# Second stage of a two-layer graph network: the residual of the first three groups added onto the output by accumulating transfers

## The edit

The second stage takes x from the output tensor itself, into which the first stage now stores it; the scratch tensor and the second load of x are gone. VectorE's residuals (`residual`, `before_residual`) and GpSimd's last one (`before_add`) are gone too. ScalarE rectifies group 0 and 1 whole (1536 elements a partition) and group 2 graph by graph, and GpSimd issues four transfers that add the rectified tile onto the output in HBM: groups 0 and 1 of 768 KB each, group 2 in two halves of 384 KB. Each waits for the one before it. The last group keeps its residual as it was.

```diff
-def l1_phase(nc, kept, x, x2, adj_t, out):
+def l1_phase(nc, kept, x, adj_t, out):
...
 (SyncE)
-                    sp.dma_start(xin[:], x_g[t + 1]).then_inc(x_loaded, 16)
+                    sp.dma_start(xin[:], out_g[t + 1]).then_inc(x_loaded, 16)
...
-                if t == groups - 1:
-                    wait_front(sp, t - 1)
-                    sp.dma_start(xin[:], x_g[t - 1]).then_inc(x_loaded, 16)
-                if t >= 2:
-                    sp.wait_ge(out_ready, t - 1)
-                    sp.dma_start(out_g[t - 2], xres[:]).then_inc(out_stored, 16)
-                    sp.wait_ge(out_stored, 16 * (t - 1))
-                if 1 <= t < groups - 1:
-                    sp.dma_start(xres[:], x_g[t - 1]).then_inc(xres_loaded, 16)
...
 (ScalarE)
+            def rectify(g):
+                z = zc[g % 2]
+                act.activation(z[:], z[:], ACT.Relu).then_inc(rectified, 1)
+
+            def rectify_before(i):
+                z = zc[(groups - 2) % 2][:, i, :]
+                act.wait_ge(shifted, groups - 2 + i + 1)
+                act.activation(z, z, ACT.Relu).then_inc(rectified, 1)
...
                         act.copy(et_hi[:], et[:]).then_inc(et_hi_ready, 1)
+                        if t >= 2:
+                            act.wait_ge(shifted, t - 1)
+                            rectify(t - 2)
+                    if t == groups - 1 and n_done == G + 1:
+                        for graph in (0, 1):
+                            rectify_before(graph)
+                    if t == groups - 1 and n_done == 2 * G - 1:
+                        rectify_before(2)
                     if t >= 1 and n_done == (G if t < groups - 1 else 2):
                         if t >= 3:
-                            act.wait_ge(out_ready, t - 2)
+                            act.wait_ge(added, 16 * (t - 2))
                         centre(END, t - 1, c[(t - 1) % 2], zc[(t - 1) % 2])
...
 (VectorE)
-                if t >= 2:
-                    residual(t - 2)
                 context_low(t)
...
-                        if i == 1:
-                            residual(t - 2)
-                        else:
-                            before_residual(i - 1)
                         value_out(SELF, i, table)
-                        before_residual(0 if i == 1 else i)
...
 (GpSimd)
                 front_inverse(t)
+                if t >= 2:
+                    add_group(t - 2)
                 for i in range(G):
                     value_low(RIGHT, i, t)
...
+            def add_group(g):
+                pool.wait_ge(rectified, g + 1)
+                if g:
+                    pool.wait_ge(added, 16 * g)
+                pool.dma_start(out_g[g], zc[g % 2][:], accum_op=ALU.add).then_inc(added, 16)
+
+            def add_before(first):
+                two = slice(first, first + 2)
+                pool.wait_ge(rectified, groups - 2 + first + 2)
+                pool.wait_ge(added, 16 * (groups - 2 + first // 2))
+                pool.dma_start(out_g[groups - 2][:, two], zc[(groups - 2) % 2][:, two, :], accum_op=ALU.add).then_inc(added, 16)
...
                 end_inverse(t - 1)
                 lows(0, t)
+                add_group(t - 2)
                 before_affine(0)
                 before_affine(1)
                 lows(1, t)
                 before_affine(2)
                 last_inverse(0)
                 lows(2, t)
+                add_before(0)
                 value_low(LEFT, G - 1, t)
...
                 last_inverse(2)
                 last_add(1)
                 last_inverse(3)
-                before_add()
+                add_before(2)
+                pool.wait_ge(added, 16 * groups)
...
-    x2 = nc.dram_tensor("x2_scratch", list(x.shape), F32, kind="Internal").ap()
+    x2 = out
```

More of the change, by code:

```diff
@@ L983, in _ @@
             values_low(B, LAST, (0, 1, 2))
-def l1_phase(nc, kept, x, x2, adj_t, out):
-    n_graphs, S, H = x2.shape
+def l1_phase(nc, kept, x, adj_t, out):
+    n_graphs, S, H = out.shape
     groups = n_graphs // G
@@ L1021, in l1_phase @@
         xin = kept["xin"]
-        xres = sb("xres", [P, G, H])
         adj_tr = sb("adj_tr", [P, G, S])
@@ L1056, in l1_phase @@
         consts_set = sem("consts_set")
-        x_loaded, xres_loaded, adj_loaded, tail_loaded = sem("x_loaded"), sem("xres_loaded"), sem("adj_loaded"), sem("tail_loaded")
-        x2_stored, out_stored = kept["x2_stored"], kept["out_stored"]
+        x_loaded, adj_loaded, tail_loaded = sem("x_loaded"), sem("adj_loaded"), sem("tail_loaded")
+        x2_stored, added = kept["x2_stored"], kept["added"]
         last_stored, final_stored = kept["last_stored"], kept["final_stored"]
@@ L1071, in l1_phase @@
         ht_hi_ready = sem("ht_hi_ready")
-        scaled, shifted, out_ready = sem("scaled"), sem("shifted"), sem("out_ready")
+        scaled, shifted, rectified = sem("scaled"), sem("shifted"), sem("rectified")
         before_step = sem("before_step")
@@ L1081, in l1_phase @@
         last_relu, last_ready, last_final = sem("last_relu"), sem("last_ready"), sem("last_final")
-        x_g = x2.rearrange("(g b) s h -> g s b h", b=G)
         l0_x_g = x.rearrange("(g b) s h -> g s b h", b=G)
@@ L1173, in iteration @@
                     sp.wait_ge(before_step, 6)
-                    sp.dma_start(x_g[groups - 2], tail_x[:]).then_inc(x2_stored, 16)
+                    sp.dma_start(out_g[groups - 2], tail_x[:]).then_inc(x2_stored, 16)
                     sp.wait_ge(x2_stored, 16 * (groups - 1))
                     sp.dma_start(tail_x[:], l0_x_g[groups - 1]).then_inc(tail_loaded, 16)
-                if t == groups - 1:
-                    wait_front(sp, t - 1)
-                    sp.dma_start(xin[:], x_g[t - 1]).then_inc(x_loaded, 16)
-                if t >= 2:
-                    sp.wait_ge(out_ready, t - 1)
-                    sp.dma_start(out_g[t - 2], xres[:]).then_inc(out_stored, 16)
-                    sp.wait_ge(out_stored, 16 * (t - 1))
-                if 1 <= t < groups - 1:
-                    sp.dma_start(xres[:], x_g[t - 1]).then_inc(xres_loaded, 16)
-            for t in range(groups):
+            for t in range(groups - 1):
                 iteration(t)
-            sp.wait_ge(out_ready, groups - 1)
-            sp.dma_start(out_g[groups - 2][:, 0:G - 1], xin[:, 0:G - 1, :]).then_inc(out_stored, 16)
             for i in range(G - 2):
@@ L1199, in _ @@
                 sp.dma_start(out[(groups - 1) * G + i], tail_x[:, i, :]).then_inc(last_stored, 16)
-            sp.wait_ge(last_ready, G - 1)
-            sp.dma_start(out[(groups - 1) * G - 1], xin[:, G - 1, :]).then_inc(last_stored, 16)
             sp.wait_ge(last_final, 1)
             sp.dma_start(out[n_graphs - 2], tail_x[:, G - 2, :]).then_inc(last_stored, 16)
-            sp.wait_ge(out_stored, 16 * (groups - 1))
-            sp.wait_ge(last_stored, 16 * G)
+            sp.wait_ge(last_stored, 16 * (G - 1))
         @block.tensor
@@ L1360, in _ @@
             last_c = c[(groups - 1) % 2]
-            before_z = zc[(groups - 2) % 2][:, G - 1, :]
             for i in range(G - 2):
@@ L1365, in _ @@
                 act.activation(last_c[:, i, 0:H], last_c[:, i, 0:H], ACT.Relu).then_inc(last_relu, 1)
-            act.wait_ge(shifted, groups - 2 + G)
-            act.activation(before_z, before_z, ACT.Relu).then_inc(last_relu, 1)
+            rectify_before(G - 1)
             act.wait_ge(last_final, 2)
@@ L1447, in context_low @@
                 dve.tensor_tensor(et_lo[:], et[:], et_hi[:].bitcast(F32), ALU.subtract).then_inc(et_lo_ready, 1)
[L1449 to L1453, removed]
             def iteration(t):
@@ L1546, in last_centre @@
                                              ALU.mult).then_inc(last_centred, 1)
[L1548 to L1554, removed]
                 def last_end(i):
@@ L1743, in last_add @@
                                    ALU.add).then_inc(last_ready, 1)
[L1745 to L1750, removed]
             def lows(i, t):
@@ L1801, in build @@
             "inv": sb("inv_b", [P, 4, G]),
-            **{name: ctx.enter_context(nc.semaphore(name)) for name in ("x2_stored", "out_stored", "last_stored", "final_stored")},
+            **{name: ctx.enter_context(nc.semaphore(name)) for name in ("x2_stored", "added", "last_stored", "final_stored")},
             "adj_diag": sb("adj_diag", [P, x.shape[0]]),
@@ L1816, in build @@
                  l0_ln_b1, (l1_biases, l1_gamma, l1_beta), (l1_w_left_t, l1_w_right_t, l1_w_self_t), adj_diag, x2)
-        l1_phase(nc, kept, x, x2, adj_t, out)
+        l1_phase(nc, kept, x, adj_t, out)
 def kernel(**inputs):
```

## The program it belongs to

```python
h = jnp.maximum(_layernorm(x), 0.0)
x = x + _L0_gnn_ref(h, adj, ...)          # first stage
h = jnp.maximum(_layernorm(x), 0.0)
x = x + _L1_gnn_ref(h, adj, ...)          # second stage, where the change is

def _L1_gnn_ref(h, adjacency, ...):
    p = jax.nn.softmax(h @ h.T / jnp.sqrt(d)); delta = p * adjacency
    attn = delta / (delta.sum(-1) + 1e-10)
    h_left, h_self, h_right = (h @ W.T + b for each of the three)
    ctx = upper(attn) @ h_left + diag(attn)[:, None] * h_self + lower(attn) @ h_right
    o = (ctx - mean(ctx)) / jnp.sqrt(var(ctx) + 1e-12) * gamma + beta
    return jnp.maximum(o, 0.0)
```

## The kernel as it stood

| | before |
|---|---|
| median of 3 runs (lowest to highest) | 351.63 us (351.63 to 351.95) |
| the profiled execution: its time, its span | 351.5 us, 349.8 us |
| granted TensorE clock, share of full speed, 8 cores | 0.986 to 0.990 |
| busy: TensorE, VectorE, ScalarE, GpSimd | 328.8, 268.5, 168.9, 215.4 us |
| stretch 315 to 325 us: TensorE, VectorE, ScalarE, GpSimd busy | 8.46, 9.67, 6.65, 8.42 us |
| stretch 325 to 330 us | 4.68, 4.86, 0.00, 4.92 us |
| stretch 330 to 335 us | 4.36, 4.90, 1.49, 4.25 us |
| stretch 335 to 340 us | 3.16, 4.96, 1.56, 4.38 us |
| stretch 340 to 350 us | 0.00, 7.14, 0.52, 4.74 us |

### Profiler output for the unedited kernel

One profiled execution on the slowest core, in us unless ns is written; L12 is line 12 of the kernel. 1 busy time (PEld: TensorE's weight loads), 2 busy tenths in 40 slices (PEclk: granted clock), 3 DMA queues, 4 the chain that ended last, 5 costly groups with the idle time before them and its releaser, 6 DMA issues. The chain is left out here.

```text
span 349.8 us, 5271 instructions; the slowest of 8 cores (348.6 to 349.8 us)
## 1 busy us (share of the span) xinstructions
PE 328.8 (94%) x1893; PEld 303.4 (87%) x1893; DVE 268.5 (77%) x572; ACT 168.9 (48%) x329; POOL 215.4 (62%) x252
## 2 busy tenths in 40 slices
PE   7999999999999999999999999899999999998860
PEld 7789889889889889889888989799989999997860
DVE  4778766657457667847778777939999889999997
ACT  2636464545348344448462595575407606717120
POOL 4025662503820993805976524459958998998984
PEclk9999999999999999999999999999999999999995
DMA  7982360100640000077000561041273000260213
GB/s 170 269 244 56 106 196 3 52 8 3 145 120 1 0 2 0 34 190 203 34 1 2 150 188 40 0 122 30 91 185 118 25 7 1 93 180 0 92 67 113
DMA packets 26570, 29.19 MB, mean 83 GB/s; under 512 B 1328, under 2 KB 26288, under 8 KB 26544
## 3 DMA queue, kind: packets, MB, share of 16 engines
q1 hardware_dynamic: 26400, 28.65, 28.7%
q10 hardware_dynamic: 144, 0.20, 0.2%
HBM read 23.34 MB, written 5.51 MB: 82 GB/s over the span
## 5 line engine op out<-in xcount | busy, mean ns | idle before, releaser
L636 DVE TENSOR_TENSOR pt_lo<-pp,pt_hi 128x512 fp32r<-128x512 f32 x48 | 32.6, 685 | 30.2 <-ACT pt_hi L458 30.2
L906 POOL TENSOR_TENSOR val_lo<-val,val_hi 128x384 fp32r<-128x384 f32 x31 | 30.2, 981 | 37.3 <-ACT val_hi L465 36.7
L458 ACT CAST pt_hi<-pp 128x512 fp32r<-128x512 f32 x48 | 28.1, 586 | 51.7 <-PE pp L354 51.7
L1223 PE MATMUL l_pq<-kept_w_hi,ht_split 128*128 128x384 f32 x144 | 49.3, 342 | 0.7 <-DVE l_val L1393 0.6
L1225 PE MATMUL l_pq<-kept_w_hi,ht_split 128*128 128x384 f32 x144 | 48.4, 336 | 0.0
L1224 PE MATMUL l_pq<-kept_w_lo,ht_split 128*128 128x384 f32 x144 | 48.4, 336 | 0.0
L1694 POOL TENSOR_TENSOR l_val_lo<-l_val,l_val_hi 128x384 fp32r<-128x384 f32 x32 | 32.6, 1044 | 2.6 <-ACT l_val_hi L1300 2.6
L465 ACT CAST val_hi<-val 128x384 fp32r<-128x384 f32 x32 | 16.1, 513 | 32.7 <-DVE val L649 32.5
L1223 PEld LDWEIGHTS l_pq<-kept_w_hi,ht_split 128*128 128x128 f32 x144 | 27.1, 188 | 2.0 <-DVE l_val L1393 2.0
L1224 PEld LDWEIGHTS l_pq<-kept_w_lo,ht_split 128*128 128x128 f32 x144 | 27.1, 188 | 0.0
L1225 PEld LDWEIGHTS l_pq<-kept_w_hi,ht_split 128*128 128x128 f32 x144 | 27.1, 188 | 0.0
(11 more groups left out here) (232 smaller groups left out, 1055.2 us busy)
## 6 DMA issues: line engine op xcount, KB each, us to landing
xres<-in_x SPq DMA_DIRECT2D x4, 768.0 KB, 6.2
xin<-x_scratch SPq DMA_DIRECT2D x4, 768.0 KB, 7.0
xin<-in_x SPq DMA_DIRECT2D x3, 768.0 KB, 9.0
x_scratch<-xres SPq DMA_DIRECT2D x3, 768.0 KB, 4.0
adj_tr<-in_adj_t SPq DMA_DIRECT2D x8, 256.0 KB, 5.4
adj_n<-in_adj SPq DMA_DIRECT2D x8, 256.0 KB, 7.0
l_xres<-x_scratch SPq DMA_DIRECT2D x2, 768.0 KB, 7.9
out<-l_xres SPq DMA_DIRECT2D x2, 768.0 KB, 4.4
```

The costliest lines, as they stand in the source:

```text
L458: act.copy(pt_hi[:, m, w, :], bank[:]).then_inc(pt_hi_ready[s], 1)
L636: dve.tensor_tensor(pt_lo[:, m, w, :], bank[:], pt_hi[:, m, w, :].bitcast(F32), ALU.subtract).then_inc(empty, 1)
L906: pool.tensor_tensor(val_lo[:, i, 0:H], val[:, i, :], val_hi[:, i, 0:H].bitcast(F32), ALU.subtract).then_inc(val_lo_ready[s], 1)
L1223: pe.matmul(out_ap, l_hi, r_hi, start=(n == 0), stop=False)
```

## On the chip

New time over old: 1.0247, so slower.

| | before | with the change |
|---|---|---|
| median of 4 runs (lowest to highest) | 351.79 us (351.63 to 351.96) | 360.50 us (360.46 to 360.79) |
| ratio, 95% interval | | 1.0247 (1.0234 to 1.0260) |
| the profiled execution: its time, its span | 351.5 us, 349.8 us | 360.53 us, 358.7 us |

A forecast was written before the change was run, and what follows sets the result against it. VectorE and GpSimd were taken as both full in the last group. The 5 us off VectorE stay hidden and the late last accumulation loses about 0.7 us, giving 352.4 us, range 350.0 to 354.6 us.

The forecast's parts named there:

- a place that the forecast had marked as harmless: Iteration of group 2, an iteration before the last: TensorE full there, so 1.75 us off VectorE would win nothing.
- the late end of the last accumulation: Tail: the last 384 KB transfer, issued after GpSimd's last inverse (344.3 us), takes 5 to 7 us, landing near 350.4 us.
- the relief of VectorE: Last group: some 5 us of residual work leaves VectorE, whose end moves forward by only 1 to 1.5 us.
- The issue of an accumulating transfer: On GpSimd, ahead of the low parts of graph 1 in the last group: about 1 us, shown by no row.
- the 1.75 us taken off VectorE: Work removed from VectorE an iteration before the last group, where TensorE is full: nothing won.
- The rectification of 1536 elements: On ScalarE, before the centring of group 2: estimated at 1.6 us.
- GpSimd's low parts of graph 1: Last group: TensorE's second context product needs them, ready at 328.8 us before; TensorE starts its last values 0 to 1 us earlier.
- the 5 us taken from VectorE: Last group: residual of group 1 (2.60 us) and three pieces of group 2, some 5 us; little reaches the end.
- The last-but-one residual: Tail, beside GpSimd's addition: may shrink from 1.35 us to about 0.6 us.
- the strongest way to the other side: Tail: accumulation lands in about 4 us, behind the last store; VectorE's 1 to 1.5 us show, giving 350.4 us.

## Afterwards

### Why the prediction was wrong

The forecast was 352.4 us in a range of 350.0 to 354.6 us; 360.5 us were measured. The direction was right. The loss is twelve times the one forecast (8.7 against 0.7 us), and the larger part of it comes from a place that the forecast had marked as harmless.

The direction was forecast for a reason that held, the late end of the last accumulation. But even with the main cause below nearly gone, in the kernel with one added pause, 3.9 us were lost (356.36 us beside 352.49 us), more than the range allowed: the tail was undersized too, and the relief of VectorE did not show beside the accumulations.

**The main cause.** Behind the issue of the first accumulating transfer, a diagonal multiply of VectorE, which reads two tiles in SBUF and takes 0.34 us when nothing is in its way, is held until GpSimd has to wait for itself: 9.05 us, the same on every core to 0.02 us. TensorE stops for want of an eviction, and the iteration of group 2 takes 32.92 us where it took 27.09 us. With one pause of GpSimd added behind its first instruction after the issue, and the accumulation unchanged, the hold is 1.50 us, that iteration 27.54 us, and the kernel 356.36 us where it took 360.50 us. With the pause two instructions later the hold is 3.27 us. With plain stores in place of accumulations, which leave the addition out, it is 1.90 us. So the moving of the data does not hold VectorE; its bytes had been done for some 3 us when the hold of 9.05 us ended. Nor does the issue alone: the multiply before it ran within the issue in 0.52 us. An eviction, which reads one tile in PSUM and one in SBUF, took its usual 0.55 us beside GpSimd's instructions.

What keeps VectorE out so long is shown in part only. After the accumulating issue GpSimd's instructions overlap by some 0.4 us instead of 0.04 us, and it may be that they leave VectorE no gap. But in the kernel before with one plain store from GpSimd added, a multiply was held for 2.63 us across four instructions that overlapped by 0.04 us at most. What an accumulating issue does inside GpSimd, so that it takes 1.50 us and not 0.98 us and leaves its instructions overlapped, no run here shows.

The Trainium skill, page "SBUF — State Buffer", section "SBUF: two separate sides", says that VectorE, in an instruction with two SBUF inputs, and a GpSimd instruction that reads SBUF exclude each other from a shared port pair: whichever starts first has it for its whole instruction, and the other blocks. The traces agree that VectorE blocks, but the length differs: here it was held across ten GpSimd instructions (9.05 us), not one, and the measurement decides.

**The second cause** is the tail. The forecast had VectorE end 1 to 1.5 us earlier and the last accumulation land 5 to 7 us after its issue, 0.6 us behind the old end of the span: a tail of about 4.2 us where it was 2.33 us. It was 5.36 us. The accumulation landed after 6.9 us on the slowest core, at the upper end, and what the forecast had not considered is that the final store beside it slows down too, from 1.9 us to 5.6 us; beside a plain store of the same size it took 2.2 us. By what the two transfers get in each other's way no run here shows. In the kernel with the pause, leaving out the last accumulation as well (and with it the residual of two graphs) took the time from 356.36 to 353.11 us, and the tail from 5.34 to 2.37 us.

**Point by point.**

- The issue of an accumulating transfer was to cost about 1 us, on GpSimd and in the last iteration: this is the step that failed. GpSimd's issue took 1.50 us in the iteration of group 2 and 1.35 us in the last one, not far off; but its cost was on VectorE, an iteration earlier, and was never in the sum. It is the 5.83 us of the iteration of group 2, the lower clock of TensorE behind its idle time included.
- In the iteration of group 2 nothing was to be won from the 1.75 us taken off VectorE, since TensorE is full: right as far as it goes. With plain stores that iteration was 0.45 us longer than before. But full engines were read as a stretch that could only fail to gain, where it could lose too: VectorE's 1.75 us did not help, and a hold beyond VectorE's slack (3.3 us fitted, 9.05 us did not) reached TensorE at once.
- The rectification of 1536 elements was estimated at 1.6 us of ScalarE: it took 1.48 to 1.49 us.
- GpSimd's low parts of graph 1, for which TensorE waits, were to come 0 to 1 us earlier in the last iteration. Counted from its start they ended 0.17 us earlier with the change (after 18.09 us, where it was 18.26 us), but 0.64 us later in the kernel with the pause and 1.16 us earlier with plain stores (medians of the cores).
- Most of the 5 us taken from VectorE was to stay hidden, and 1 to 1.5 us to show: with plain stores the last iteration was 2.23 us shorter and the kernel 1.3 us faster, so the size of the relief was about right, and a little low for VectorE's end (1.78 us earlier, both iterations taken together). With accumulations and the pause the last iteration was only 0.34 us shorter (36.50 us). In its trace GpSimd came to that iteration 0.5 us later than with plain stores, the small instructions of its norm's inverse took longer (one 1.23 us, 0.20 us before), and its low parts of the last graph ended 1.9 us later; no run takes these apart.
- The last-but-one residual was to shrink from 1.35 to about 0.6 us: it took 0.55 us.
- As the strongest way to the other side, the last accumulation might have landed in about 4 us: it took 6.9 us, and 6.2 us as a median of the two halves. Plain stores of the same size took 3.1 us.

### What to carry to other kernels

A transfer issued from GpSimd can have a price on VectorE, not only on GpSimd: look for VectorE instructions with two SBUF inputs in the microseconds behind the issue, and for the next point where GpSimd has to wait for itself. If GpSimd has a long unbroken run of work there, one cheap wait in it can be worth more than the move itself (here about 4 us, or 4.8 us with each kernel taken beside the kernel before measured with it, where the moved work gained 1.3 us, with plain stores that leave the addition out). And look twice before you put an accumulating transfer last: here it took twice as long as a plain store of its size (6.2 against 3.1 us), and the store beside it took 5.6 us instead of 1.9 us.

### What the runs showed of the hardware that was not expected

- An accumulating transfer of 768 KB took 8.2 us to land and one of 384 KB 6.2 us, where plain stores from the same engine took 4.2 and 3.1 us. The Trainium skill, page "DMA: Bandwidth & Descriptors", section "Anatomy of one DMA — SWDGE (gpsimd) path", fits a transfer from GpSimd by 2.0 us plus its bytes at 436 GB/s; the estimate from that is 3.8 and 2.9 us. The plain stores come near it, the accumulating ones take about twice as long.
- The hold has the same length on all eight cores to 0.02 us, although the transfer's landing differed from 7.1 to 8.3 us among them. A wait so constant points to the engines' own order of instructions, not to memory.
- TensorE's idle time was followed by a lower clock. On the slowest core the granted clock was 0.82 in the 5 us after the hold and 0.50, that is 1.2 GHz, in the next 5 us, and the scores took 2.90 us where they took 1.59 us at 2.4 GHz. On the other cores it was 0.74 to 0.96 in those next 5 us. In the kernel with the pause it was 1.00 from 300 to 325 us on the slowest core. Windows of the change on that core, in the columns as above:

```profile
305.00:310.00 5.00, 3.47 (x21) 3.14 (x19) 5.00 (x1) 1.03 (x3) 5.00 (x7) 1.00 0.65 112
310.00:315.00 5.00, 2.34 (x11) 2.02 (x11) 5.00 (x9) 0.00 (x0) 4.92 (x6) 0.82 0.00 0
315.00:320.00 5.00, 5.00 (x20) 4.90 (x20) 3.42 (x12) 0.74 (x2) 1.58 (x5) 0.50 0.00 0
```
